# Closing stage of a selective-scan layer on stacked 128-row tiles, with the two directions summed in PSUM during the scan

**Trace summary.** How to read it: one execution, slowest core, us unless ns; L and a number is a source line. 1 busy time by engine, 2 the same in 40 slices (tenths; PEclk the granted TensorE clock), 3 DMA queues, 4 the chain that set the end, 5 groups by cost and what they waited for, 6 DMA issues and landing times. The chain is left out here.

```text
span 2845.4 us, 43437 instructions; the slowest of 8 cores (2802.2 to 2845.4 us)
## 1 busy us (share of the span) xinstructions
PE 2350.4 (83%) x13642; PEld 1702.7 (60%) x13642; DVE 2601.3 (91%) x2471; ACT 2341.3 (82%) x3908; POOL 2303.0 (81%) x909
## 2 busy tenths in 40 slices
PE   4988888898888888888888888887887678887599
PEld 1746666676666666666666666666665554443498
DVE  5969999999999999999999999999999977699843
ACT  3449999999999999999999999999999865477621
POOL 2349999999999999999999999999999944442310
PEclk9989999888999999999999999999999989798588
DMA  3431112111111111211112121111111259446730
GB/s 85 127 105 43 57 47 63 42 61 49 50 56 49 61 56 42 64 42 61 56 47 63 38 61 49 50 60 39 53 48 38 71 125 213 142 176 217 230 98 9
DMA packets 78970, 216.56 MB, mean 76 GB/s; under 512 B 12428, under 2 KB 17430, under 8 KB 78135
## 3 DMA queue, kind: packets, MB, share of 16 engines
q1 hardware_dynamic: 74548, 200.35, 23.3%
q0 software_dynamic: 3392, 12.98, 1.5%
q10 hardware_dynamic: 804, 0.46, 0.1%
HBM read 137.04 MB, written 76.71 MB: 75 GB/s over the span
## 5 line engine op out<-in xcount | busy, mean ns | idle before, releaser
L1337 DVE TENSOR_TENSOR_SCAN arena<-banks,carry,arena 128x512 f32<-128x512 f32 x1728 | 2046.8, 1263 | 18.5 <-ACT banks L1014 16.7
L804 POOL TENSOR_TENSOR arena<-arena 128x1536 f32<-128x1536 f32 x576 | 1972.5, 3482 | 0.2 <-issue 0.2
L1701 PE MATMUL banks<-cst,arena 128*128 128x128 f32 x10512 | 1361.4, 279 | 346.9 <-DVE arena L1337 171.2
L1701 PEld LDWEIGHTS banks<-cst,arena 128*128 128x128 f32 x10512 | 1179.0, 143 | 763.7 <-DVE arena L1337 575.6
L1014 ACT ACTIVATE banks<-arena,aneg 128x512 f32<-128x512 f32 x1728 | 1195.8, 692 | 106.4 <-DVE arena L1337 103.1
L1024 ACT ACTIVATE arena<-banks,cct 128x384 f32<-128x384 f32 x1152 | 651.2, 565 | 12.3 <-PE banks L1701 11.4
L1696 PE MATMUL banks<-arena,cst 128*128 128x512 f32 x612 | 319.1, 604 | 0.7 <-ACT arena L964 0.7
L783 POOL TENSOR_TENSOR arena<-arena 128x1024 f32<-128x1024 f32 x54 | 129.3, 2394 | 37.0 <-DVE arena L1299 37.0
L1434 DVE TENSOR_TENSOR_SCAN arena<-arena 128x768 f32<-128x768 f32 x66 | 118.2, 1814 | 4.7 <-DMA h_d<-arena 2.5
L1873 PE MATMUL banks<-y_hi,w 128*128 128x384 f32 x384 | 113.6, 374 | 0.0
L1617 PE MATMUL banks<-arena,wdl 97*128 97x512 f32 x216 | 112.9, 607 | 0.6 <-ACT cct L960 0.3
(11 more groups left out here) (158 smaller groups left out, 1954.4 us busy)
## 6 DMA issues: line engine op xcount, KB each, us to landing
arena<-bc_d SPq DMA_DIRECT2D x144, 512.0 KB, 3.8
h_d<-arena SPq DMA_DIRECT2D x96, 384.0 KB, 2.4
arena<-u_d SPq DMA_DIRECT2D x36, 256.0 KB, 4.0
z_d<-arena SPq DMA_DIRECT2D x18, 256.0 KB, 2.1
u_d<-arena SPq DMA_DIRECT2D x4, 1152.0 KB, 6.0
arena<-u_d SPq DMA_DIRECT2D x36, 128.0 KB, 4.2
yf_d<-arena SPq DMA_DIRECT2D x18, 256.0 KB, 4.3
yb_d<-arena SPq DMA_DIRECT2D x18, 256.0 KB, 4.3
```

What stands on the lines that cost most here:

```text
L804: pool.tensor_tensor(dbu[:, g % DBU_RING, ks, :], du[:, c % 2, ks, :], b, ALU.mult).then_inc(dBu_ready, 1)
L1337: dve.tensor_tensor_scan(h[:, g % H_RING, k, :], DA[k % 2][:, :], dbu[:, g % DBU_RING, k, :], carry[:, n, k:k + 1], ALU.mult, ALU.add).the ...
L1701: return pe.matmul(to, of, ident, start=first, stop=True, is_transpose=True, skip_group_check=True)
```

**Old kernel.**

| what | value |
|---|---|
| time, median of 3 runs | 2826.84 us (2821.13 to 2828.01) |
| profiled execution, its own span (core 3, the slowest of 8) | 2845.4 us; cores 2802.2 to 2845.4 |
| busy share of the span: PE, DVE, ACT, POOL | 83%, 91%, 82%, 81% |
| head, scan, closing stage, in the profiled core | 0 to 215, 215 to 2311, 2311 to 2440 us |
| a 128x512 matmul of the scan (L1696) | 604 ns mean |
| granted TensorE clock of core 3 | 0.944 mean |
| moved by DMA | 216.56 MB, 76 GB/s mean |

**Reference program.**

```python
# first layer; L = 96*96 = 9216 tokens, d = 192 channels, N = 16 states
xz = einsum('bchw,ce->bhwe', gn(x), W_in) + b_in;  xx, z = split(xz, 2)
xc = silu(depthwise3x3(xx) + b_dw)
xl = [flat, flat, flipped, flipped]                  # 4 groups of 192 rows: 768 rows in all
x_dbl = xl @ W_x;  delta = softplus(x_dbl[..., :6] @ W_delta + b_delta)
h_t = exp(dt * A) * h_(t-1) + (dt * u_t) * B_t       # for each row and each of 16 states
y_t = sum_n h_t * C_t + Dv * u_t
yh  = y1 + y2 + flip(y3) + flip(y4)                  # forward groups, and backward groups flipped
yn  = (yh - mean) * rsqrt(var + 1e-5) * ln_g + ln_b  # over the 192 channels of a token
x1  = x + (yn * silu(z)) @ W_out
# second layer: group norm of x1, gated scans of 4 directions of 256 channels,
# merged by two linear maps and a sigmoid gate, projected and added to x1
```

**Patch.** During the second half of the scan the direction that the first half stored is loaded again and added to the PSUM banks by three matmuls a chunk, two with the identity and one with a matrix that swaps the 64-row halves, the tokens read backwards. What is stored then is the sum, as three tiles of 128 rows of a chunk and its mirror chunk; z is laid out in the same way. The closing stage has 18 units of 256 tokens and their 256 mirror tokens, without an addition on VectorE, and one turn less between its first and last step. Its loads are one DMA for y and one for z for 1,024 tokens, in four slots; two y, two z and two thirds of x are issued in the last chunk of the scan, and then a third y. The last chunk's sum stays in SBUF. x1 is stored by chunks from within the stage.

```diff
 STEPS = range(-N - LEAD - 1, (NCH + 1) * N)
-ADD, TURN, STATS, RSTD, SHIFT, NORM, BACK, SCALE, GATE, OUT, RESIDUAL = 0, 0, 1, 1, 2, 2, 2, 3, 3, 4, 4
-LATE = 0
+TURN, STATS, RSTD, SHIFT, NORM, BACK, SCALE, GATE, OUT, RESIDUAL = 0, 0, 0, 1, 1, 1, 2, 2, 3, 3
 LAST_LAG = RESIDUAL
-N_RING, G_RING = 2, 3
+N_RING, G_RING, IN_RING = 2, 3, 4
 D_STEPS = (5, 7)
+OTHER_STEPS = (9, 11, 14)
+MID = NCH // 2
+UB, UT = TB // 2, T // 2
 SC_RING = 8
 H_RING, DBU_RING = 3, 3
...
         u_d = nc.dram_tensor("u_d", [D, L], F32).ap()
         bc_d = nc.dram_tensor("bc_d", [2, N, T], F32).ap()
-        z_d = nc.dram_tensor("z_d", [D, L], F32).ap()
-        yf_d = nc.dram_tensor("yf_d", [D, L], F32).ap()
-        yb_d = nc.dram_tensor("yb_d", [D, L], F32).ap()
+        z_d = nc.dram_tensor("z_d", [MID, 128, PAIRS * T], F32).ap()
...
+        met = [MID + i for i in (3, 4, 5, 6, 7, 0, 1, 2, 8)]
         def folded(c):
             return divmod(c - 1, NPASS + 1) if 1 <= c <= NDIR * (NPASS + 1) else None
...
+        def unit(u):
+            return met[u // 2], u // 2, u % 2 * UT
+        def y_of(j):
+            return ys if j == MID - 1 else o_in[:, j % IN_RING, 0]
+        def x_of(chunk, at):
...
             barrier(sp, 0)
             def store_y(c):
-                at = bass.ds(c * T, T)
                 sp.wait_ge(y_copied, PAIRS * (c + 1))
-                sp.dma_start(yf_d[0:128, at], ys[:, 0, :]).then_inc(y_stored, 16)
-                sp.dma_start(yb_d[0:128, at], ys[:, 1, :]).then_inc(y_stored, 16)
-                sp.dma_start(yf_d[128:D, at], ys[0:64, 2, :]).then_inc(y_stored, 16)
-                sp.dma_start(yb_d[128:D, at], ys[64:128, 2, :]).then_inc(y_stored, 16)
+                sp.dma_start(y_d[c], ys.rearrange("p k t -> p (k t)")).then_inc(y_stored, 16)
+            def load_other(c):
+                sp.wait_ge(y_stored, 16 * c)
+                sp.dma_start(ys.rearrange("p k t -> p (k t)"), y_d[NCH - 1 - c]).then_inc(other_in, 16)
             def spread_b(c, p):
...
+            def load_y(j):
+                wait(sp, post_turned, 2 * UB * (j - IN_RING + 1))
+                sp.dma_start(o_in[:, j % IN_RING, 0].rearrange("p k t -> p (k t)"), y_d[met[j]]).then_inc(post_y_in[j % IN_RING], 16)
+            def load_z(j):
+                wait(sp, post_gated, 4 * (j - IN_RING + 1))
+                sp.dma_start(o_in[:, j % IN_RING, 1].rearrange("p k t -> p (k t)"), z_d[met[j] - MID]) \
+                    .then_inc(post_z_in[j % IN_RING], 16)
+            def load_x(third):
+                at = slice(third * L // 3, (third + 1) * L // 3)
+                sp.dma_start(xr[:, at], x[0, :, at]).then_inc(post_x_in[third], 16)
+            def load_ahead(p):
+                last = NCH - 1
+                if p == 2:
+                    sp.wait_ge(decay_ready, KT * N * last)
+                    sp.wait_ge(du_ready, KT * NCH)
+                    load_x(0)
+                    sp.wait_ge(dBu_ready, 2 * N * last)
+                    load_x(2)
+                if p == 4:
                     sp.wait_ge(dt_ready, KT * NCH)
...
+                    sp.wait_ge(d_added, 2 * last)
+                    sp.wait_ge(xdbl_psum, last)
+                    for j in range(2):
+                        load_y(j)
+                        load_z(j)
+                if p == 7:
+                    sp.wait_ge(d_added, 2 * NCH)
                     sp.wait_ge(xdbl_psum, NCH)
...
+                    load_y(2)
...
                         store_y(c - 1)
-                    if c == NCH - 1 and p in (5, 7):
-                        load_sums((p - 5) // 2)
+                    if p == 4 and c >= MID:
+                        load_other(c)
+                    if c == NCH - 1:
+                        load_ahead(p)
...
             barrier(sp, 1)
...
+            def store_x1(j):
+                sp.wait_ge(x1_ready, 4 * (j + 1))
+                for chunk in (met[j], NCH - 1 - met[j]):
+                    at = bass.ds(chunk * T, T)
+                    sp.dma_start(x1_d[0, :, at], xr[:, at]).then_inc(x1_stored, 16)
+            load_z(2)
+            load_y(3)
+            load_z(3)
+            load_x(1)
+            for j in range(IN_RING, MID):
+                if j < MID - 1:
+                    load_y(j)
+                load_z(j)
...
+            def gate(u):
+                _, j, at = unit(u)
+                z = o_in[:, j % IN_RING, 1]
+                pool.wait_ge(post_z_in[j % IN_RING], 16 * (j // IN_RING + 1))
+                for i, ks in enumerate((slice(0, 2), slice(2, 3))):
+                    pool.wait_ge(post_scaled, 2 * u + i + 1)
+                    norm = o_g[:, u % G_RING, ks, :]
...
+            def silu_z(i):
+                act.wait_ge(z_psum, i + 1)
+                wait(act, z_stored[i % Z_RING], 16 * (i // Z_RING))
+                j = i % PAIRS // 2
+                act.activation(p_z[:, i % Z_RING, :], ZP[i % Z_RING][:, :], ACT.Silu, bias=bzs[:, j:j + 1]).then_inc(z_silu, 1)
...
                 act.wait_ge(d_added, 2 * (c + 1))
-                wait(act, y_stored, 64 * c)
+                wait(act, y_stored, 16 * c)
+                wait(act, other_added, PAIRS * (c - MID + 1))
                 act.copy(ys[:, pair, :], Y[pair][:, :]).then_inc(y_copied, 1)
...
+            def normalise(u):
+                act.wait_ge(post_shift, u + 1)
+                wait(act, post_back, 2 * (u - N_RING + 1))
+                for i in range(TB):
+                    side = slice(i % 2 * D, (i % 2 + 1) * D)
+                    act.activation(o_n[:, u % N_RING, i // 2, side], bank[u % 2 * 2 + i // 2][:, side], ACT.Identity,
+                                   bias=nm[:, u % 2, i:i + 1], scale=rs[:, u % 2, i:i + 1]).then_inc(post_norm, 1)
+            def scale_norm(u):
+                wait(act, post_out, u - G_RING + 1)
+                for i, (ks, of) in enumerate(((slice(0, 2), bank[4]), (slice(2, 3), bank[5][:, 0:UT]))):
+                    act.wait_ge(post_back, 2 * u + i + 1)
+                    act.activation(o_g[:, u % G_RING, ks, :].rearrange("p k t -> p (k t)"), of, ACT.Identity,
+                                   bias=(vec, rest)[i][:, 4 + i:5 + i], scale=(vec, rest)[i][:, 2 + i:3 + i]).then_inc(post_scaled, 1)
             turns([(NORM, normalise), (SCALE, scale_norm), (RSTD, one_over_deviation)])
...
+            def add_residual(u):
+                c, _, at = unit(u)
+                m, psum = NCH - 1 - c, bank[6 + u % 2]
+                ahead, behind = x_of(c, at), x_of(m, T - UT - at)
+                dve.wait_ge(post_out, u + 1)
+                for third in {c // 6, m // 6}:
+                    dve.wait_ge(post_x_in[third], 16)
+                dve.tensor_tensor(ahead, psum[0:C, 0:UT], ahead, ALU.add).then_inc(x1_ready, 1)
+                dve.tensor_tensor(behind, psum[0:C, UT:T][:, ::-1], behind, ALU.add).then_inc(x1_ready, 1)
+            def statistics(u):
+                if u % 2:
+                    dve.wait_ge(x1_ready, 2 * (u + 1))
+                    for chunk in (unit(u)[0], NCH - 1 - unit(u)[0]):
+                        dve.bn_stats(bnst[:, chunk * 6:(chunk + 1) * 6], xr[:, chunk * T:(chunk + 1) * T])
+            turns([(SHIFT, shift), (STATS, token_statistics), (RESIDUAL, add_residual), (RESIDUAL, statistics)])
             barrier(dve, 2)
...
+            def project_z(i):
                 pe.wait_ge(z_bias, 1)
                 pe.wait_ge(conv_weights_ready, 3)
...
+                wait(pe, z_silu, i - Z_RING + 1)
+                p, k = divmod(i, PAIRS)
+                c, m = MID + p, MID - 1 - p
+                to, ahead, behind = ZP[i % Z_RING], xr[:, c * T:(c + 1) * T], xr[:, m * T:(m + 1) * T][:, ::-1]
+                if k < 2:
+                    mm = pe.matmul(to[:, :], wzs[:, 0:128], behind if k else ahead, start=True, stop=True)
+                else:
+                    pe.matmul(to[0:64, :], wzs[:, 128:D], ahead, start=True, stop=True)
+                    mm = pe.matmul(to[64:128, :], wzs[:, 128:D], behind, start=True, stop=True)
+                mm.then_inc(z_psum, 1)
             def project(i):
...
                     .then_inc(d_added, 1)
+            def add_other(c, k):
+                pe.wait_ge(other_in, 16 * (c - MID + 1))
+                lhs, of = ((ident, 1), (ident, 0), (swap[:, :], 2))[k]
+                pe.matmul(Y[k][:, :], lhs, ys[:, of, ::-1], start=False, stop=True, skip_group_check=True) \
+                    .then_inc(other_added, 1)
...
                     add_skip(g // N, D_STEPS.index(g % N))
+                if MID * N <= g < NCH * N and g % N in OTHER_STEPS:
+                    add_other(g // N, OTHER_STEPS.index(g % N))
                 if made := piece(g, XDBL_AT):
...
+            def turn_sums(u):
+                _, j, at = unit(u)
+                wait(pe, post_norm, TB * (u - 1))
+                if j == MID - 1:
+                    pe.wait_ge(y_copied, PAIRS * NCH)
+                else:
```

(148 more changed lines are left out.)

55 lines of the change are left out of this document (25 added, 30 removed).

**After the run.** Run time went down by 0.56%.

The changed kernel takes 2805.72 us where the kernel before takes 2826.84 us (medians of five runs each; two more runs leave the median of before where it was). The ratio is 0.9944, with a 95% interval of 0.9917 to 0.997. A second series of runs gave 0.993 (0.9891 to 0.9968). The range of the forecast, 2783 to 2815 us, holds the time; the gain is 21 us where 28 were forecast.

A forecast was written before the change was run, and what follows sets the result against it. The prediction took VectorE to bound the scan, and TensorE and the arrival of loads in turn to bound the closing stage. Its terms, 29 + 14 - 15 = 28 us gained, gave 2799 us, range 2783 to 2815.

The forecast's parts named there:

- 28 were forecast: Whole kernel: net gain of 28 us, from 29 + 14 - 15, nearly all in the closing stage.
- the 26 us of addition: Closing stage: the sum of directions, 26.0 us, leaves VectorE, and waits for its loads go with it.
- full tiles take 29 us off TensorE: Closing stage: turns with 108 full-tile instructions each and the projection take TensorE 83 us for 112, 29 less.
- the shorter lags give 15 back: Closing stage: one turn less between dependent steps makes TensorE wait, giving back about 15 us.
- a unit of 4.4 us, where TensorE needs 3.5: Closing stage: a chain of about 5 us between two turns makes a unit 4.4 us at full clock; TensorE needs 3.5.
- 0.167 us for each of the 216 full-tile turns: Closing stage: both turns have 108 full-tile instructions at about 0.167 us each, 18 + 18 us.
- 14 us from the waits for loads: Closing stage: of 22 us of waits, 12.6 for VectorE's loads and 9.4 at the start, 14 us are credited.
- a wait of 9.4 us at the start of the stage: Closing stage: this starting wait goes, as the first pairs are loaded in the last chunk and about 4 MB less moves.
- the additions in the scan cost nothing: Scan: 27 new 512-column matmuls, about 16 us, fall into TensorE's slack, as VectorE bounds the scan; counted as nothing.
- the head stays: Head, before the scan: no change in time was expected.
- the second layer stays, as the early store of x1 only frees GpSimd: Second layer: no change in time, because storing x1 early only frees GpSimd.

**Why the forecast came out near the time, and which of its terms did not.**

**The main cause of the measured gain is that the backward direction is no longer loaded and added in the closing stage.** With only that left out of the kernel before, on its old tiles, the stage took 108.6 to 108.8 us (die medians), where the kernel before took 123.8 us on its faster die and the changed kernel takes 105.3 to 106.0. That is 15 of the 18 us that the stage gave. The whole kernel then takes 0.9891 of the time of before (0.9844 to 0.9938), no more than the changed kernel with 0.9944 and 0.993. What went is waiting and a low clock (a median of 0.92 in the stage for 0.85), not VectorE's work. On two cores of before, in the closing stage:

```profile
2300.00:2416.00 116.00, 100.82 (x407) 52.23 (x405) 78.86 (x234) 68.43 (x152) 45.72 (x36) 0.90 0.78 197
```

```profile
2308.00:2439.00 131.00, 118.80 (x408) 60.09 (x408) 74.58 (x236) 69.16 (x152) 45.23 (x38) 0.73 0.73 175
```

The same instructions keep TensorE busy 98.61 us with the backward direction left out and the clock at 0.92. In the first of these cores it is 100.82 us and the rest is idle time, in the second it is 118.80 us at a clock of 0.73. Where no load was late, the first core's unit took 4.8 us with the addition in place, the same as without it, so the 26 us of addition cost nothing in the pace. Where TensorE did wait for the addition, the addition had itself waited for its loads. On that first core (releaser, total us, times, and in the first line the longest):

```profile
PE banks L1772 <- DVE arena L1354: 8.0, 5, 4.9
  DMA arena<-yb_d: 9.0, 5
```

The first line is TensorE's wait for the sum of directions, the second VectorE's wait, before that sum, for the backward direction to land. This points to the loads. But the experiment took the addition and its loads away together, and their shares of the 15 us were not measured apart.

**Forecast: full tiles take 29 us off TensorE, the shorter lags give 15 back, and 14 us of time remain. This is the step that failed.** All that the change does beside leaving out the backward direction is worth about 3 us of the stage, the 108.7 us of the old tiles without that direction against 105.3 to 106.0. The work did shrink. At like clocks (0.92 and 0.91) TensorE is busy 98.6 us in the old tiles and 74.6 us in the new, 24 us less. But the shorter work bought no pace. The old stage, once its loads are in time, is a row of TensorE instructions without a gap, 4.76 us a unit. In the new one TensorE works for about 3.6 us a unit and waits for the rest of its 5.17. On most cores the seventeen units from the first output projection to the last take 83 to 84 us in the new kernel and 79 to 80 us in the old tiles. The 3 us come from the start of the stage instead: the first projection starts 17.1 us after the last scan, for 24.9 to 25.1. Two runs measured parts of that start. With the new kernel's loads put behind the barrier it took 21.8 to 23.5 us, and with projection and residual one turn later 20.7 us.

**Forecast: a unit of 4.4 us, where TensorE needs 3.5.** The kind was right, the size was not. The unit is 5.17 us, longer than the old one at full clock, so 28 us by eighteen units go in waiting and not 15. The estimate had followed one unit from its statistics to the turn back. The loop that binds is longer: over two turns it goes through the gate, the projection and the next turn as well, and VectorE's own order puts 1.3 us of statistics of x1 into it. With these moved into an idle gap, two units took 9.09 us for 10.35; with projection and residual a turn later, a unit took 4.7 us. Both show the loop. Neither is a clear gain in time: ratios to before of 0.9884 (0.9821 to 0.9947) and 0.9892 (0.9831 to 0.9954), for 0.993 (0.9891 to 0.9968). On seven cores of eight in each run the stage had a mean clock of 0.83 to 0.89 and took 104.9 to 110.8 us, where the changed kernel's cores at 0.95 took 105.3. At like clocks it was ahead: 106 us at 0.87 and 110.6 us at 0.83, where the changed kernel took 113.1 us at 0.85. What lowered the clock was not isolated.

The forecast took 0.167 us for each of the 216 full-tile turns without a row for it. They measured 0.16 us (40.5 us, less 5.5 of the last scan).

**Forecast: 14 us from the waits for loads.** It measured 15 us with the backward direction left out of the kernel before, but by another path in part. The forecast counted a wait of 9.4 us at the start of the stage. That start hardly moved: the first projection came 24.9 to 25.1 us after the last scan, for 25.8 to 26.0 in the kernel before (its faster die). What went lay later in the stage, as late loads and as low clock. The start fell to 17.1 us only in the changed kernel, with its earlier loads and one turn less. With the loads of the changed kernel put behind the barrier, its stage took 8 to 14 us more; at the same clock of 0.95 it was 5.5 us more, and the rest came with a lower clock.

**Forecast: the additions in the scan cost nothing.** Right: the scan takes 2103.6 us after and 2105.2 before (die medians), with 27 more matmuls. VectorE is busy 2099 of 2112 us in the profile after.

**Forecast: the head stays.** It gave 4 to 6 us: 190.9 to 191.2 us, for 196.8 in the kernel before and 195.0 to 195.5 in the run without the backward direction, whose head is the same as that of before. The cause is not settled. It is not the pairing of the 64-row z matmuls: at full width the head took 192.2 us. What remains is the other side of the new z layout, 27 tiles for ScalarE in place of 36, and ScalarE's wait of 11 us for a z store, which only the kernel before has; neither was tried alone. In the changed kernel ScalarE waits as long elsewhere in the head (11.6 us for VectorE's part of the convolution, on core 4), so the lost wait need not be the gain.

**Forecast: the second layer stays, as the early store of x1 only frees GpSimd.** Right, 239.7 to 240.6 us for 239.7.

So that 28 us stands near 21 is luck in part: 29 - 15 = 14 us was credited to tiles and lags, where the whole rest of the change is worth 3 in the stage, and nothing to the head, which gave about 5.

The Trainium skill says, in "TensorE: Matmul & The Clock Gate", section "HAM oscillation — how this bites in real kernels", that a wait for data between tiles can put TensorE's clock back down, so that the next tile begins slowly. Core 0 of the run without the backward direction agrees: between the scan and the stage TensorE waits 4.0 us at the barrier, its clock is 0.50 in the ten microseconds from 2313 us, and then 1.00 from 2333 us on, while it has almost no gap (busy 68.47 of 70 us). Core 1 of the kernel before, below, kept a low clock for 75 us without a gap.

**What to carry to other kernels.**

Before a saving on the busiest engine is counted as time, follow the loop that returns to it in the new order, through every engine and for as many turns as it spans, and add up its durations: the largest of that sum per unit and of each engine's work is the pace. Here the second fell by a quarter, from 4.76 to 3.6 us, and the first became the pace at 5.17. A stage that waits for its loads is first to be relieved of those it can do without; here leaving out one direction's loads and their addition was worth 15 of the 18 us that the stage gave. The start of a stage is a sum of its own, beside the pace: earlier loads and one turn less brought the first projection 8 us forward. In a program of in-order engines, work that nobody waits for (here the statistics of x1) belongs where its engine is idle and not ahead of an instruction in the loop.

**What the runs showed of the hardware that was not expected.**

Two matmuls of 64 output rows each, into the lower and the upper half of one bank, ran side by side: they started 0.01 us apart and took 0.64 and 0.59 us in the two passes, about 1.1 us for the pair, where two of full width took 1.9 us one after the other. The Trainium skill says the like in "TensorEngine Tiling (Array Packing)", section "Tiling Modes": tiles of the array work independently and can run matmuls in parallel. The trace agrees.

The granted clock can be low without any idle time. Core 1 of before was busy throughout these 75 us and was granted two thirds of full speed in the mean. The last line is a part of the first stretch, at 0.81:

```profile
2328.00:2353.00 25.00, 25.00 (x86) 13.30 (x86) 16.25 (x54) 15.90 (x36) 9.94 (x8) 0.67 1.03 242
2353.00:2378.00 25.00, 25.00 (x72) 11.51 (x70) 13.79 (x48) 12.72 (x29) 9.91 (x8) 0.66 1.02 229
2378.00:2403.00 25.00, 25.00 (x76) 12.28 (x76) 15.10 (x51) 14.07 (x32) 8.94 (x8) 0.66 0.88 202
2339.00:2351.00 12.00, 12.00 (x45) 5.90 (x44) 9.02 (x28) 7.01 (x16) 4.97 (x4) 0.81 1.03 232
```

With the backward direction left out, the same instructions ran at 1.00 in the middle of the stage on core 0. What lowers the clock there no run isolates: the DMA engines were nearly full in one and at 0.64 in the other, and the other die was the faster one in that profile.
